# Row sums from the addition of x, and squared differences summed on ScalarE, in the second stage of a two-layer graph network

**Trace summary.** How to read it: one execution, slowest core, us unless ns; L and a number is a source line. 1 busy time by engine, 2 the same in 40 slices (tenths; PEclk the granted TensorE clock), 3 DMA queues, 4 the chain that set the end, 5 groups by cost and what they waited for, 6 DMA issues and landing times.

```text
span 2604.2 us, 54278 instructions
## 1 busy us (share of the span) xinstructions
PE 2398.5 (92%) x14252; PEld 2014.3 (77%) x14252; DVE 2348.1 (90%) x5422; ACT 1798.0 (69%) x3948; POOL 1813.7 (70%) x1630
## 2 busy tenths in 40 slices
PE   0139999999999999999999999979999999999998
PEld 0028888888888888888888888858888888888886
DVE  4939999999999889999999999979999999999998
ACT  0019988988989889889989889844444444444444
POOL 2766777777777767777777777767777777777775
PEclk9969999999999999999999999979999999999999
DMA  5335656666666666565565565545555555544442
GB/s 89 95 101 175 188 184 184 186 185 183 186 185 184 185 168 187 183 186 185 184 186 185 185 186 183 186 132 147 151 151 148 150 149 149 146 144 142 135 128 60
DMA packets 231419, 419.78 MB, mean 161 GB/s; under 512 B 48884, under 2 KB 153460, under 8 KB 231004
## 3 DMA queue, kind: packets, MB, share of 16 engines
q1 hardware_dynamic: 176588, 315.35, 35.1%
q0 software_dynamic: 51200, 94.10, 18.2%
q10 hardware_dynamic: 3584, 9.83, 1.3%
HBM read 248.41 MB, written 181.85 MB: 165 GB/s over the span
## 4 chain that ended last, share of the span: by engine, by line
PE 51%; issue 16%; DVE 14%; ACT 10%; DMA 4%; POOL 3%; DVEq 1%; SPq 0%; ACTq 0%; POOLq 0%
PE psum L1035 11%; PE psum L1051 11%; PE psum L1155 8%; DVE st_d L868 5%; PE psum L1188 4%; PE psum L1062 4%; ACT work L591 3%; PE psum L1019 3%; POOL onehot L459 3%; ACT xt_hi L575 3%; PE psum L1179 2%; PE psum L1045 2%; DMA trow<-typ_slots 2%; PE psum L1073 2%; DVE work L908 2%
## 5 line engine op out<-in xcount | busy, mean ns | idle before, releaser
L487 POOL TENSOR_TENSOR xt_lo<-work,xt_hi 128x512 fp32r<-128x512 f32 x392 | 501.3, 1299 | 295.6 <-ACT xt_hi L575 295.6
L908 DVE SCALAR_TENSOR_TENSOR work<-work,psum 128x1024 f32<-128x1024 f32 x400 | 486.3, 1216 | 11.4 <-issue 10.8
L914 DVE TENSOR_REDUCE work<-work 128x256 f32<-128x1024 f32 x400 | 486.4, 1216 | 7.0
L1051 PE MATMUL psum<-root_hi,ht_hi 128*128 128x256 f32 x1568 | 435.7, 278 | 0.0
L1051 PE MATMUL psum<-root_lo,ht_hi 128*128 128x256 f32 x1568 | 435.7, 278 | 0.0
L1051 PE MATMUL psum<-root_hi,ht_lo 128*128 128x256 f32 x1568 | 435.6, 278 | 0.0
L591 ACT ACTIVATE work<-work,nb_d,rs_d 128x256 f32<-128x256 f32 (+1 forms) x784 | 410.5, 614 | 1.3 <-DVE nb_d L887 1.3
L1155 PE MATMUL psum<-root_sb,work 128*128 128x256 f32 x1600 | 380.4, 381 | 0.8 <-ACT work L666 0.8
L857 DVE TENSOR_TENSOR work<-psum,work 128x512 f32<-128x512 f32 x392 | 270.0, 689 | 57.6 <-PE psum L1051 41.8
L847 DVE SCALAR_TENSOR_TENSOR ht_lo<-psum,ht_hi 128x512 fp32r<-128x512 f32 x392 | 267.9, 683 | 55.8 <-ACT ht_hi L563 47.0
L1155 PEld LDWEIGHTS psum<-root_sb,work 128*128 128x128 f32 x1600 | 289.5, 191 | 32.5 <-ACT work L666 1.2
(11 more groups left out here) (124 smaller groups left out, 5348.8 us busy)
## 6 DMA issues: line engine op xcount, KB each, us to landing
work<-in_x SPq DMA_DIRECT2D x195, 512.0 KB, 5.6
out_y<-work SPq DMA_DIRECT2D x195, 512.0 KB
src_rows<-work SPq DMA_DIRECT2D x200, 128.0 KB, 4.2
agg<-work SPq DMA_DIRECT2D x200, 128.0 KB, 4.4
work<-src_rows SPq DMA_DIRECT2D x200, 128.0 KB, 2.1
work<-agg SPq DMA_DIRECT2D x200, 128.0 KB, 2.0
trow<-typ_slots ACTq DMA_DIRECT2D x31, 240.0 KB, 2.9
work<-in_x,src_sb POOLq DMA_INDIRECT x200, 5.5
```

The costliest lines, as they stand in the source:

```text
L487: nc.gpsimd.tensor_tensor(xt_lo[:, b, k, 0:4 * m], xt[:, k, 0:4 * m], xt_hi[:, b, k, 0:4 * m].bitcast(F32), ALU.subtract).then_inc(xt_spli ...
L908: nc.vector.scalar_tensor_tensor(out_ap, four, scalar, w_ap, op, ALU.mult).then_inc(e.prod, 1)
L914: nc.vector.tensor_reduce(msg[:, b, :].rearrange("p (b o) -> p o b", o=4), prod[:, b, :].rearrange("p (o b i) -> p o b i", o=4, i=4), AX.X ...
L1051: last = nc.tensor.matmul(psum[0:m, ZB, a * D:(a + 1) * D], part[:, j, t * m:(t + 1) * m], root[:, j, :], start=False, stop=(a == 1 and j ...
```

**Timings so far.**

| | before |
|---|---|
| time, median of 3 runs | 2609.15 us (2603.33 to 2610.51) |
| profiled execution, its own time | 2606.03 us |
| span of its trace | 2604.2 us |
| VectorE busy over the span | 2348.1 us (90%) |
| TensorE busy, matmul | 2398.5 us (92%) |
| ScalarE busy | 1798.0 us (69%) |
| from 2200 to 2400 us of the span: TensorE, VectorE, ScalarE busy | 197.60, 195.49, 98.33 us |
| granted TensorE clock from 2200 to 2400 us | 1.00 |

**Task.**

```python
def _layernorm(x, axis=-1, eps=1e-05):
    m = jnp.mean(x, axis=axis, keepdims=True)
    v = jnp.var(x, axis=axis, keepdims=True)
    return (x - m) / jnp.sqrt(v + eps)

# rgcn_layer: 16 relations, W[r] block-diagonal with 64 blocks of 4 x 4
out = x @ root + bias
for r in range(16):
    mask = edge_type == r
    s = segment_sum(x[src] * mask, dst, N)
    h = s / maximum(segment_sum(mask, dst, N), 1)
    out = out + blockdiag(h, W[r])

# x: [100000, 256], 25000 edges sorted by dst
h = relu(rgcn_layer(x, src, dst, edge_type, W1, root1, bias1))
y = _layernorm(x + rgcn_layer(h, src, dst, edge_type, W2, root2, bias2))
```

**Patch.** VectorE's addition of x becomes a `scalar_tensor_tensor` with an accumulator output, which gives the sum of each row. One small operation turns the sum into the mean with a minus sign. ScalarE sums the squares of row minus mean in one pass, and its square root takes that sum with the scale 1/256. VectorE's `bn_stats` and `bn_aggr` in the second stage are gone. The order of steps changes in the lists of ScalarE and VectorE.

```diff
+            def p_squares(n):
+                b, q = n.at % 2, n.at % 8
+                act.wait_ge(p_minus, n.times(1, 1))
+                if n.at >= 1:
+                    act.wait_ge(p_sd, n.n)
+                nc.scalar.activation(squares[:, :], ze[:, q, :], ACT.Square, bias=minus_e[:, b:b + 1],
+                                     accum_out=square_e[:, b:b + 1]).then_inc(p_square, 1)
+
             def p_deviation(n):
...
-                nc.scalar.activation(sd_e[:, b:b + 1], mv_e[:, b, 1:2], ACT.Sqrt,
-                                     bias=eps_col[:, :]).then_inc(p_sd, 1)
+                nc.scalar.activation(sd_e[:, b:b + 1], square_e[:, b:b + 1], ACT.Sqrt, bias=eps_col[:, :],
+                                     scale=1.0 / D).then_inc(p_sd, 1)
...
-            p_slots(act, ((6, p_normalise), (2, p_carry), (0, p_tx_copy), (4, p_deviation), (1, p_t2_copy)))
+            p_slots(act, ((6, p_normalise), (2, p_carry), (0, p_tx_copy), (4, p_squares), (1, p_t2_copy), (4, p_deviation)))
...
             def p_add_x(n):
...
-                nc.vector.tensor_tensor(ze[:, q, :], psum[:, Z2[n.at % 2], 0:D], xd[:, q, :], ALU.add).then_inc(p_z, 1)
-
-            def p_statistics(n):
-                b, q = n.at % 2, n.at % 8
...
-                nc.vector.bn_stats(st_e[:, b, :], ze[:, q, :]).then_inc(p_st, 1)
+                nc.vector.scalar_tensor_tensor(ze[:, q, :], psum[:, Z2[n.at % 2], 0:D], 1.0, xd[:, q, :], ALU.mult,
+                                               ALU.add, accum_out=total_e[:, b:b + 1]).then_inc(p_z, 1)
+
+            def p_minus_mean(n):
+                b = n.at % 2
                 dve.wait_ge(p_z, n.times(1, 1))
                 if n.at >= 2:
-                    dve.wait_ge(p_mv, n.times(1, -1))
...
                     dve.wait_ge(p_nb, n.times(1, -1))
-
-            def p_moments(n):
-                b = n.at % 2
-                nc.vector.bn_aggr(mv_e[:, b, :], st_e[:, b, :]).then_inc(p_mv, 1)
+                    dve.wait_ge(p_square, n.times(1, -1))
+                nc.vector.tensor_scalar(minus_e[:, b:b + 1], total_e[:, b:b + 1], -1.0 / D, None,
+                                        ALU.mult).then_inc(p_minus, 1)
...
-                nc.vector.scalar_tensor_tensor(nb_e[:, b:b + 1], mv_e[:, b, 0:1], -1.0, rs_e[:, b:b + 1], ALU.mult,
+                nc.vector.scalar_tensor_tensor(nb_e[:, b:b + 1], minus_e[:, b:b + 1], 1.0, rs_e[:, b:b + 1], ALU.mult,
                                                ALU.mult).then_inc(p_nb, 1)
 
-            p_slots(dve, ((2, p_messages), (4, p_add_x), (2, p_sum), (4, p_statistics), (1, p_hidden),
-                          (4, p_before_moments), (1, p_suffix), (4, p_moments), (5, p_scale)))
+            p_slots(dve, ((2, p_messages), (4, p_add_x), (2, p_sum), (1, p_hidden), (4, p_minus_mean), (1, p_suffix),
+                          (5, p_scale)))
```

More of the change, by code:

```diff
@@ L162, in program @@
         slot_ix = sb("slot_ix", [P, NCH], I32)
-        st_e = sb("st_e", [P, 2, 6])
-        mv_e = sb("mv_e", [P, 2, 2])
-        sd_e, rs_e, nb_e = (sb(s, [P, 2]) for s in ("sd_e", "rs_e", "nb_e"))
+        total_e, minus_e, square_e, sd_e, rs_e, nb_e = (
+            sb(s, [P, 2]) for s in ("total_e", "minus_e", "square_e", "sd_e", "rs_e", "nb_e"))
+        squares = sb("squares", [P, D], BF16)
         work = sb("work", [P, 7 * (SL + 2)])
@@ L257, in program @@
         p_xd, p_y_out = sems("p_xd", 8), sems("p_y_out", 8)
-        (p_tx, p_txc, p_m1, p_hadd, p_t2, p_t2c, p_m2, p_z, p_st, p_mv, p_sd, p_rs, p_nb, p_y) = (
-            sem(f"p_{s}") for s in ("tx", "txc", "m1", "hadd", "t2", "t2c", "m2", "z", "st", "mv", "sd", "rs", "nb",
+        (p_tx, p_txc, p_m1, p_hadd, p_t2, p_t2c, p_m2, p_z, p_minus, p_square, p_sd, p_rs, p_nb, p_y) = (
+            sem(f"p_{s}") for s in ("tx", "txc", "m1", "hadd", "t2", "t2c", "m2", "z", "minus", "square", "sd", "rs", "nb",
                                     "y"))
@@ L682, in p_t2_copy @@
                 nc.scalar.activation(het[:, n.at % 2, :], psum[:, T2, 0:D], ACT.Relu).then_inc(p_t2c, 1)
+            def p_squares(n):
[5 more added lines that the diff above has]
+                                     accum_out=square_e[:, b:b + 1]).then_inc(p_square, 1)
             def p_deviation(n):
                 b = n.at % 2
-                act.wait_ge(p_mv, n.times(1, 1))
+                act.wait_ge(p_square, n.times(1, 1))
                 if n.at >= 2:
                     act.wait_ge(p_rs, n.times(1, -1))
-                nc.scalar.activation(sd_e[:, b:b + 1], mv_e[:, b, 1:2], ACT.Sqrt,
-                                     bias=eps_col[:, :]).then_inc(p_sd, 1)
+                nc.scalar.activation(sd_e[:, b:b + 1], square_e[:, b:b + 1], ACT.Sqrt, bias=eps_col[:, :],
+                                     scale=1.0 / D).then_inc(p_sd, 1)
             def p_normalise(n):
@@ L972, in p_add_x @@
             def p_add_x(n):
-                q = n.at % 8
+                b, q = n.at % 2, n.at % 8
+                if n.at >= 2:
+                    dve.wait_ge(p_minus, n.times(1, -1))
                 dve.wait_ge(p_m2, n.times(1, 1))
@@ L977, in p_add_x @@
                     dve.wait_ge(p_y_out[q], n.used(8))
-                nc.vector.tensor_tensor(ze[:, q, :], psum[:, Z2[n.at % 2], 0:D], xd[:, q, :], ALU.add).then_inc(p_z, 1)
-            def p_statistics(n):
-                b, q = n.at % 2, n.at % 8
+                nc.vector.scalar_tensor_tensor(ze[:, q, :], psum[:, Z2[n.at % 2], 0:D], 1.0, xd[:, q, :], ALU.mult,
+                                               ALU.add, accum_out=total_e[:, b:b + 1]).then_inc(p_z, 1)
+            def p_minus_mean(n):
+                b = n.at % 2
                 dve.wait_ge(p_z, n.times(1, 1))
                 if n.at >= 2:
-                    dve.wait_ge(p_mv, n.times(1, -1))
-                nc.vector.bn_stats(st_e[:, b, :], ze[:, q, :]).then_inc(p_st, 1)
-            def p_before_moments(n):
-                dve.wait_ge(p_st, n.times(1, 1))
-                if n.at >= 2:
                     dve.wait_ge(p_nb, n.times(1, -1))
-            def p_moments(n):
-                b = n.at % 2
-                nc.vector.bn_aggr(mv_e[:, b, :], st_e[:, b, :]).then_inc(p_mv, 1)
+                    dve.wait_ge(p_square, n.times(1, -1))
+                nc.vector.tensor_scalar(minus_e[:, b:b + 1], total_e[:, b:b + 1], -1.0 / D, None,
+                                        ALU.mult).then_inc(p_minus, 1)
             def p_scale(n):
```

**Effect.** Run time stayed within half a per cent, down by 0.35%.

The changed kernel took 2595.72 us, the median of 6 runs, beside 2604.1 us for the kernel before in the same comparison. The ratio is 0.9965, with a 95% interval from 0.9949 to 0.998: faster by 0.35%, between 0.2 and 0.5%.

The account below looks back on a forecast made before the run. VectorE, 33.70 us a pass, was taken to bound the second stage, then TensorE at 32.9 us. With some 0.35 us of stall a pass takes 33.25 us; 0.45 x 23 with written-out slots saves about 11 us: 2598 us, range 2589 to 2611.

Parts of the forecast that it names:

- a gain of over 0.3%: Whole kernel: faster by over 0.3%, chance 0.55, against 0.35 for within 0.3% and 0.10 for slower.
- What set the pace before: Second stage: VectorE sets the pace by a little, 33.70 us for 8 slots against TensorE's 32.9 us.
- The cap: Second-stage loop: at most VectorE's distance to TensorE can be won, 0.8 us of a pass, 18 us over 23 passes.
- The part of the cap that doesn't come: Loop turn: VectorE's pause still reaches TensorE through messages, sum and carry, leaving some 0.35 us of stall in a pass.
- the cost of the accumulator: VectorE's addition of x: writing the accumulator behind it adds 0.1 to 0.2 us of a slot, priced by no row.
- VectorE's gain: Second stage: VectorE gains 0.1 to 0.25 us of a slot, 0.8 to 2 us of a pass.
- The small operation: VectorE's list: the new operation on the row sum adds about 0.1 us of a slot.
- ScalarE's room: ScalarE, busy about half the time: one more pass of 0.6 to 0.8 us fits ahead of its wait for TensorE's transposes.
- The other side: Messages to sum, and ScalarE's list: added work costs 0.1 us in each of 200 slots, 2629 us; slower has chance 0.10.

**Why the prediction was right.**

It gave 2598 us, 11 us less than the 2609.15 us that the kernel before had then, with a range of 2589 to 2611 us. Measured were 2595.72 us beside 2604.1 us, 8.4 us less between the medians and 9 us by the ratio of 0.9965. That the time itself came within 3 us is in part luck, as the median of the kernel before fell by 5 us with three more runs. The prediction held a gain of over 0.3% for likelier than not; the interval, 0.2 to 0.5%, doesn't settle that limit.

The main cause: VectorE, the longer of two nearly equal engines in the second stage, got 0.31 us shorter in each slot. Of that 0.43 us came through in a pass of 8 slots, and then TensorE, with 4.11 us of its own for a slot, set the pace.

- **What set the pace before.** The prediction took VectorE for the longer engine of the second stage by a little, with TensorE close behind. That held: with an unused statistics pass put back into the changed kernel, and all else of the change kept, a pass of the loop went from 33.27 to 33.76 us and the ratio from 0.9965 to 0.9996. VectorE's slot is 4.15 us before, 3.84 us after the change, and 4.15 us again with the pass put back.
- **The cap.** It took the most that could be won as the distance from VectorE's pass, 33.70 us, to eight of TensorE's slots of 4.11 us, 32.9 us. That held. VectorE's slot got 0.31 us shorter, 2.5 us of a pass, and only 0.43 us of a pass came through. With the statistics pass left out of the old kernel and nothing put in its place a pass was 33.28 us, no less: the rest wasn't eaten by the new work, it became VectorE's wait for the hidden product, the one that TensorE makes the hidden rows from. From 1800 to 2560 us the profile has none of this wait before and 32.3 us after, 1.4 us of a pass; from start to start of VectorE's operations it is 2.04 us of a pass, which is all that was missing.
- **The part of the cap that doesn't come.** It left 0.35 us of a pass to a stall of TensorE at VectorE's loop turn, through messages, sum and carry. Measured were 0.37 us: one TensorE slot in eight is 4.48 us. The path is shown, but the prediction has no working for the size, so that it came out so closely is in part luck. With VectorE's suffix matrix, which the messages don't wait for, moved ahead of the hidden rows, into VectorE's wait, that slot fell to 4.22 us and the pass to 33.02 us, with the pause itself unchanged.
- **The term that was mis-sized: the cost of the accumulator.** The prediction put its write at 0.1 to 0.2 us of VectorE's slot, with no row to price it, and VectorE's gain at 0.1 to 0.25 us (its own terms, 0.4 less 0.1 less 0.1 to 0.2, give 0.1 to 0.2 us). The read of the accumulator has a record of its own of 83 ns, but the sum of messages starts at the same moment, and from the start of the addition to the start of the sum it is 0.34 us, as before (0.33 us). So the accumulator cost VectorE 0.01 us at most. The small operation took 0.06 us from start to start where 0.1 us was put, and the gain was 0.31 us. The miss didn't show in the time: by the prediction's own sum 0.1 us of a slot, 0.8 us of a pass, was already all that TensorE leaves to win. The Trainium skill, VectorE: DVE Perf Modes, section Two Vector instructions with no wait between them, says that an operation with an accumulator output is two instructions; the trace agrees, with one `DVE_READ_ACCUMULATOR` for each of the additions.
- **ScalarE's room.** The prediction held its extra pass, 0.6 to 0.8 us, for free. That held. The pass is 0.51 us and its accumulator's read 0.19 us, in the gap ahead of the wait for the transposed hidden rows, and the kernel without that pass (the old one with the statistics left out) had the same loop pass within 0.01 us. There is no table load beside it either: the whole execution has two, of 1283 ns, before as after. The Trainium skill, ScalarE: Activation LUTs, section Table sets: the hidden batching unit, says that functions are loaded in named sets, so that functions of one set share a load and a change of set takes another; the trace has none between square and square root, which alternate here.
- **The other side.** The fear was that work between messages and sum, and ScalarE's longer list, would cost 0.1 us of a slot. Neither did: from the addition to the sum it is 0.34 us after and 0.33 us before, and ScalarE's list took nothing. But that the place of an operation can cost time was shown elsewhere: with the old kernel's statistics pass moved behind the hidden rows, and its aggregation behind the scale step, nothing being added, a pass of the loop became 34.03 us and the ratio 1.0028.

**What to carry to other kernels.**

Where two engines are both nearly full, the gain from relieving the longer one is at most the distance to the other, however much is taken off: here 2.5 us of VectorE's pass went, 0.8 us was the distance, and 0.43 us came back. Read both engines' slot from start to start, not their busy sums, before the change is sized. Then look for the loop between the two, here hidden product, messages, sum, carry, product with root2: an operation that doesn't belong to it should stand in the wait ahead of it, not inside it. Here that was worth another 0.25 us of a pass.

**What was not expected of the hardware.**

- An accumulator output on a VectorE operation of 128x256 cost 0.01 us at most in the flow: 417 ns with it, 418 ns without, and the read of 83 ns lay beside the start of the next operation.
- On ScalarE the read has a record of 190 ns. In the loop the engine waits for TensorE behind it, 0.86 us in the mean, so what it would cost in a full list isn't shown.
- VectorE stopped for 0.47 to 0.49 us at each turn of its loop from 2200 to 2280 us in the kernel before, in the changed one and in three of the experiments, also in slots in which it had waited for TensorE; in the one where the aggregation ended the list it was 0.39 us. What the pause is made of isn't shown. TensorE shows no such pause: in the kernel with the suffix matrix moved it was busy for all of the 200 us from 2200 to 2400 us.
